# Gate multiplications of the attention phase moved into the next query stage in halves, and an early exponential

**Trace summary.** One profiled execution on the slowest core, in us unless ns is written; L12 is line 12 of the kernel. 1 busy time (PEld: TensorE's weight loads), 2 busy tenths in 40 slices (PEclk: granted clock), 3 DMA queues, 4 the chain that ended last, 5 costly groups with the idle time before them and its releaser, 6 DMA issues.

```text
span 2244.4 us, 32543 instructions; the slowest of 8 cores (2230.9 to 2244.4 us)
## 1 busy us (share of the span) xinstructions
PE 1846.1 (82%) x12788; PEld 1154.1 (51%) x12788; DVE 311.1 (14%) x897; ACT 547.4 (24%) x647; POOL 93.6 (4%) x92
## 2 busy tenths in 40 slices
PE   1055329999999999999999979999999767787883
PEld 0011004444444444447887758888888633454442
DVE  0001590000000000000000000000000056544223
ACT  0054000000001000000101000101111066798993
POOL 1011000000000000000000000000000000000000
PEclk7589559999999999999999989999999878999997
DMA  9999002455555555435350073444431257655315
GB/s 160 165 160 149 7 0 38 57 57 58 58 59 58 58 58 58 57 47 69 55 79 21 15 90 71 76 74 74 76 72 46 67 159 161 150 150 124 92 53 94
DMA packets 231000, 177.96 MB, mean 79 GB/s; under 512 B 123587, under 2 KB 219076, under 8 KB 226372
## 3 DMA queue, kind: packets, MB, share of 16 engines
q0 software_dynamic: 155408, 85.53, 32.3%
q1 hardware_dynamic: 73140, 73.57, 12.9%
q10 hardware_dynamic: 2304, 16.78, 2.2%
HBM read 194.27 MB, written 67.11 MB: 116 GB/s over the span
## 4 chain that ended last, share of the span: by engine, by line
PE 70%; DVE 8%; ACT 6%; DMA 5%; another core or an unknown queue 5%; issue 4%; DVEq 1%; SPq 0%; POOL 0%; ACTq 0%; POOLq 0%
PE psB L345 10%; PE psA L345 10%; PE pg L345 10%; PE pg L560 7%; PE psB L560 7%; PE psA L560 7%; ACT arena L760 6%; DMA arena<-xT 4%; PE pg L481 4%; PE psA L481 4%; PE psB L481 3%; PE pav L668 2%; DVE arena L303 2%; DVE arena L300 2%
## 5 line engine op out<-in xcount | busy, mean ns | idle before, releaser
L345 PE MATMUL pg<-arena,wstr 128*128 128x512 bf16 x1024 | 237.1, 388 | 68.5 <-DVE arena L303 68.5
L345 PE MATMUL psB<-arena,wstr 128*128 128x512 bf16 x1024 | 223.6, 379 | 0.0
L345 PE MATMUL psA<-arena,wstr 128*128 128x512 bf16 x1024 | 223.6, 379 | 0.0
L345 PEld LDWEIGHTS pg<-arena,wstr 128*128 128x128 bf16 x1024 | 100.8, 98 | 203.3 <-issue 87.4
L760 ACT ACTIVATE arena<-psA,konst 128x1024 bf16<-128x1024 f32 x160 | 178.3, 1114 | 65.9 <-PE psA L753 63.5
L760 ACT ACTIVATE arena<-psB,konst 128x1024 bf16<-128x1024 f32 x160 | 178.0, 1112 | 6.3 <-PE psB L753 4.7
L560 PE MATMUL pg<-wstr,arena 128*128 128x256 bf16 x1408 | 162.5, 275 | 14.1 <-DMA wstr<-bwT 14.1
L345 PEld LDWEIGHTS psA<-arena,wstr 128*128 128x128 bf16 x1024 | 100.2, 98 | 120.8
L345 PEld LDWEIGHTS psB<-arena,wstr 128*128 128x128 bf16 x1024 | 100.2, 98 | 120.8
L560 PEld LDWEIGHTS pg<-wstr,arena 128*128 128x128 bf16 x1408 | 139.0, 99 | 31.9 <-issue 14.5
L560 PE MATMUL psA<-wstr,arena 128*128 128x256 bf16 x1344 | 152.4, 273 | 0.0
(11 more groups left out here) (114 smaller groups left out, 1379.2 us busy)
## 6 DMA issues: line engine op xcount, KB each, us to landing
arena<-xT POOLq DMA_DIRECT2D x32, 512.0 KB, 24.1
wstr<-wqT POOLq DMA_DIRECT2D x16, 1024.0 KB, 15.4
wstr<-bwT POOLq DMA_DIRECT2D x8, 2048.0 KB, 19.3
gH<-vsb SPq DMA_DIRECT2D x128, 128.0 KB, 1.8
arena<-gH ACTq DMA_DIRECT2D x16, 1024.0 KB, 5.6
out<-arena POOLq DMA_DIRECT2D x16, 1024.0 KB, 15.9
Qs<-vsb SPq DMA_DIRECT2D x64, 128.0 KB, 1.9
wstr<-wkT POOLq DMA_DIRECT2D x8, 1024.0 KB, 14.8
```

Of the source, the lines that this page charges most:

```text
L345: em.emit("T", lambda E, pp=pp, sl=sl, ch=ch, ts=ts: nc.tensor.matmul(pp[:, :], wbuf[sl][:, ch * 128:(ch + 1) * 128], xnT[:, ch * T + ts * ...
```

**Timings so far.**

- time, median of 3 runs: 2245.48 us (2244.78 to 2250.08)
- profiled execution, time: 2245.94 us
- its span, slowest core (core 5): 2244.4 us; the cores 2230.9 to 2244.4
- mean granted TensorE clock, core 5: 0.921
- PE busy: 1846.1 us (82%)
- VectorE (DVE) busy: 311.1 us (14%)
- ScalarE (ACT) busy: 547.4 us (24%)
- GpSimd (POOL) busy: 93.6 us (4%)
- phase D on core 5: from about 1795 us to the end

**Reference program.**

```
def reference(x, Wq, bq, Wk, bk, Wv, bv, base_W, router_W, lora_A, lora_B):
    # x: (4, 2048, 4096) f32; 32 query heads, 16 KV heads, head size 128
    xn = _layernorm(x, axis=-1)
    # attention
    q = (xn @ Wq.T + bq); k = (xn @ Wk.T + bk); v = (xn @ Wv.T + bv)
    ...
    scores = jnp.einsum('bgkqd,bkld->bgkql', q, k) * SCALE      # SCALE = 1/sqrt(32)
    scores = jnp.where(causal, scores, -jnp.inf)
    w = jax.nn.softmax(scores, axis=-1)
    s = jnp.einsum('bgkql,bkld->bgkqd', w, v)
    ...
    # gate: base_W product plus top-2 of 8 LoRA experts of rank 16
    g = _silu(base + inc * SCALING)
    return x + s * g
```

**Change tried.**

- At the start of phase D ScalarE gets one more activation, an exponential of one column into an unused scratch tile. It waits for nothing.
- Each gate multiplication of 128 x 2048 becomes two of 128 x 1024. For stages 0 to 2 they are emitted one by one in units 2 to 9 of the next stage, behind the masks of the unit; for stage 3 all eight follow the last unit, as before. The accumulating DMA follows the second half of a block.
- The loads of the gate, issued by ScalarE, wait for counts that match the halves.

```diff
--- before.py
+++ after.py
@@ -578,6 +578,9 @@
                         waits=[fcnt(pname)], inc=("f_gst%d" % psl, 16))
 
         if "D" in PHASES:
+            em.emit("S", lambda E: nc.scalar.activation(
+                trow[:, 0:1], konst[:, 0:1], AF.Exp,
+                bias=konst[:, 0:1], scale=1.0))
             CBM_W = [("cbm", em.c("cbm")), ("cbu0", em.c("cbu0")),
                      ("cbu1", em.c("cbu1"))]
             B_ST = [("f_qkst0", 16 * use.get("qkst0", 0)),
@@ -636,7 +639,7 @@
             def emit_g(qs, qc):
                 w = []
                 if qs > 0:
-                    w.append(("dfin", 4 * (qs - 1) + qc + 1))
+                    w.append(("dfin", 8 * (qs - 1) + 2 * (qc + 1)))
                 elif qs == 0 and qc < 2:
                     w += G_ST
                 r0 = qs * 512 + qc * 128
@@ -688,6 +691,27 @@
                                ("dofq%d" % qc, 16 * max(0, qs - 1))],
                         inc=("f_" + pname, 1))
 
+            def emit_fin(qsf, qc, half, SEV):
+                r0 = qsf * 512 + qc * 128
+                c0 = qc * 2048 + half * 1024
+                w = SEV + [("dg%d" % qc, 16 * (qsf + 1)),
+                           ("dofq%d" % qc, 16 * qsf),
+                           ("dfin", em.c("dfin"))]
+                em.emit("V", lambda E, qsf=qsf, qc=qc, c0=c0, half=half:
+                        nc.vector.tensor_mul(
+                            s_slab[qsf % 2][:, c0:c0 + 1024],
+                            s_slab[qsf % 2][:, c0:c0 + 1024],
+                            g_slot[qc][:, half * 1024:(half + 1) * 1024]),
+                        waits=w, inc=("dfin", 1))
+                if half == 1:
+                    em.emit("P", lambda E, qc=qc, r0=r0, qsf=qsf: E.dma_start(
+                        out[r0:r0 + 128, :],
+                        s_slab[qsf % 2][:, qc * 2048:(qc + 1) * 2048],
+                        accum_op=ALU.add),
+                        waits=[("dfin", em.c("dfin")), ("dpre", 64)],
+                        inc=("dofq%d" % qc, 16))
+
+            fin_q = []
             kuse = {i: 0 for i in range(4)}
             quse = {i: 0 for i in range(8)}
             batch_ctr = 0
@@ -781,6 +805,8 @@
                             emit_vload(qs + 1)
                         if u in (4, 7, 10, 13):
                             emit_g(qs, (u - 4) // 3)
+                        if fin_q and 2 <= u <= 9:
+                            emit_fin(*fin_q.pop(0))
                         qh_ctr += 1
                     if u == 16:
                         for qc in range(4):
@@ -793,21 +819,13 @@
                         pend = ctx
                 SEV = [("f_pav0", em.c("f_pav0")), ("f_pav1", em.c("f_pav1")),
                        ("f_pg0", em.c("f_pg0")), ("f_pg1", em.c("f_pg1"))]
-                for qc in range(4):
-                    r0 = qs * 512 + qc * 128
-                    w = SEV + [("dg%d" % qc, 16 * (qs + 1)),
-                               ("dofq%d" % qc, 16 * qs),
-                               ("dfin", em.c("dfin"))]
-                    em.emit("V", lambda E, qc=qc, qs=qs: nc.vector.tensor_mul(
-                        s_slab[qs % 2][:, qc * 2048:(qc + 1) * 2048],
-                        s_slab[qs % 2][:, qc * 2048:(qc + 1) * 2048], g_slot[qc][:, :]),
-                        waits=w, inc=("dfin", 1))
-                    em.emit("P", lambda E, qc=qc, r0=r0, qs=qs: E.dma_start(
-                        out[r0:r0 + 128, :], s_slab[qs % 2][:, qc * 2048:(qc + 1) * 2048],
-                        accum_op=ALU.add),
-                        waits=[("dfin", em.c("dfin")), ("dpre", 64)],
-                        inc=("dofq%d" % qc, 16))
-                    out_ct += 1
+                if qs < 3:
+                    fin_q = [(qs, qc, half, SEV)
+                             for qc in range(4) for half in range(2)]
+                else:
+                    for qc in range(4):
+                        for half in range(2):
+                            emit_fin(qs, qc, half, SEV)
             em.emit("Y", lambda E: E.nop(),
                     waits=[("dofq%d" % qc, 64) for qc in range(4)])
 
```

**Forecast.** In the attention phase, 450 of 2244 us, exponentials, matmuls and masks were taken to hold one another, with VectorE not binding on average. Terms: 11.9 + 1.3 + 1 - 1 - 0.3 = 13 us saved, so 2232.5 us, range 2227 to 2239.5.

**Effect.** The edit hardly moved the run time (-0.17%).

The changed kernel takes 2243.84 us (median of 38 runs), the kernel before 2246.16 us (39 runs, the same chips). The ratio is 0.9983, 95% interval 0.9977 to 0.9989: 2.5 to 5 us faster, where 13 us were forecast. Both medians are over all executions, a few of which fell in a slower state of the chip (the cores of one die at a lower granted clock), and the ratio goes by the others alone. The profiled execution took 2242.14 us.

What follows compares the result with a forecast made beforehand.

Steps and rivals of the forecast that it cites:

- The block of multiplications holds up TensorE at a stage change: Attention phase, three stage changes: masks wait behind VectorE's 9.48 us of gate multiplications; removing TensorE's waits saves 11.9 us.
- The matmuls at a lower granted clock behind the first two waits: After the first two stage changes matmuls ran at half speed for some 3 to 5 us; shorter gaps return 1 us.
- The table load leaves the path: Start of the attention phase: the exponential's table is loaded while ScalarE has nothing to do, saving 1.3 us.
- The halves hide in VectorE's gaps: Units 2 to 9 of the next stage: about 1.15 us per half, nearly all hidden, 1 us added over 24 halves.
- The tail grows by 0.3 us: After the last unit: the same multiplications and last stores, but eight instructions for four, adding 0.3 us.
- The strongest way to a slower kernel: Each half delays its unit's masks or PSUM release by 1.15 us, 28 us over 24, about 2260 us; slower 0.03.
- The step that failed: Stage 1: output transfers spread over key and query loads at DMA share 0.76, making a smaller gain likelier; no size given.

**Why the prediction was right in direction and wrong in size.**

The main cause of the small gain: moving the gate multiplications also moved the output stores that hang on them, into the part of stage 1 (the second of the four query stages) where gates, keys, queries and values are loaded, and TensorE then waited for queries, 8.4 to 14.8 us on the eight cores. It cost 12.3 us of the stage (88.5 us with the stores, 76.2 us with them cut to 16 columns), and gave back most of what the change had won; the kernel became 0.17% faster, about 4 us, where 13 us had been forecast.

- *The block of multiplications holds up TensorE at a stage change: 5.63, 5.27 and about 1 us.* Right, and a little small. The three waits fell to 0.35, 0.50 and 0.61 us. With stage 0's stores cut to 16 columns in both kernels stage 1 went from 83.9 to 76.2 us, 7.7 us for the block; with these stores delayed to units 3 to 9 in both from 96.7 to 88.5, 8.2 us. Stage 2 fell by 6.4 us and stage 3 by 1.7 us. The matmuls at a lower granted clock behind the first two waits, priced at 1 us, are in these differences and weren't measured apart (from 1860 to 1885 us on core 5 the clock was 0.68 before and 1.00 after).
- *The table load leaves the path, 1.3 us.* Right: TensorE's wait for the first exponential fell from 2.10 to 0.82 us on core 5.
- *The halves hide in VectorE's gaps, 1 us in all.* Right: with the stores cut, stage 1 took 76.2 us with eight halves in its units, less than 83.8 minus the 5.63 us of the wait. The price of a half alone wasn't measured.
- *The tail grows by 0.3 us.* Too small for VectorE: four multiplications took 9.48 us, eight halves 10.53. It didn't show in the time from the last matmul to the end, 31.5 us before and 30.6 after.
- *The strongest way to a slower kernel: each half delays its unit by its full length.* It was the wrong rival. The danger was in the DMA engines.
- *The step that failed:* "A smaller gain is likelier than a larger one, since the transfers of the output spread over loads of keys and queries (DMA share 0.76 in stage 1)". The mechanism was named and got no term in the sum. The mean share of 0.76 made it look affordable; in order of time it was 0.88 from 1860 to 1885 us on core 5, while the stores ran at the start of the stage, and 0.83 from 1885 to 1915 us, behind them. With the stores issued 21 to 48 us behind the stage's first exponential, instead of 4 to 11 us, the first window had 0.37 and the second 0.99, and in the second keys, queries and values got 10.4% of the engines instead of 49.2%. That it is the place of the stores, and not the halves, the kernel before shows: with nothing but stage 0's stores delayed to units 3, 5, 7 and 9, its stage 1 grew from 83.8 to 96.7 us and the kernel by 0.54%. At the stage change the stores had cost nothing, for with them cut to 16 columns there stage 1 took 83.9 us: on core 5 the query loads issued up to 1858 us, four units ahead, had landed before the first store at 1862.44, the next were issued at 1879.18, and TensorE waited for none of them, so the stores ran in time that was free.
- *The load of values is not the culprit.* On core 5 it took 35 us to issue instead of 6, and on four of the cores the query load that TensorE waited longest for could be issued only behind it. But with it moved four units later stage 1 still took 87.6 us: TensorE then waited, on every core, for a query load issued ahead of the values, 11.90 us on core 5 for one that took 34.73 us to land. Gate loads moved to units 11 to 14 brought 3.6 us (84.9 us).
- *Why stage 1 alone.* The stores of the next two stages were spread in the same way, and no core waited for queries there. Loads are issued four units ahead, and a unit is longer: 6.7 us in stage 2 and 9.6 us in stage 3 (107.2 and 153.8 us by 16), against 4.8 us in stage 1 (76.2 by 16, with the stores cut). That the longer lead is the reason is argued, not tested.
- *Why the time gained less than the mean core.* The mean span fell by 6.5 us, the slowest core's by 3.8 us. Stage 1 took 83.0 to 84.3 us before and 85.1 to 92.6 us after: the new wait differs from core to core, and in this execution the core that ended last, core 1, had the longest stage 1 and also the longest stage 2 (109.7 us). Which core ends last changes from one execution to the next.

The Trainium skill ("DMA: Bandwidth & Descriptors", Queues, rings and completion order) says that each DMA engine goes round its queues packet by packet, a packet being a bundle of descriptors, typically 9 to 17. Such turns would give a queue of small transfers few bytes, and the bytes agree: from 1885 to 1915 us on core 5 the stores moved 3.27 MB, keys, queries and values 0.60 MB. The turns themselves no run here shows: what the profile counts as packets was 447 to 690 in this kernel, but 453 to 4661 with the gate loads moved to units 11 to 14, and no run changed the packet size.

**What to carry to other kernels.**

When work is moved off a critical engine, list the transfers that hang on it and where they will fall now: read the DMA share of the stage in order of time and by queue, not as a mean. A burst of large stores placed where the loads are already in hand can be free, and the same bytes a few units later can cost more than the stall that was removed (here 12.3 us for 7.7). If the multiplications are to be spread, the stores should be kept clear of the stage's loads, or the loads issued further ahead. The first was tried in part only (two halves to a unit, stage 1 at 87.0 us), the second not at all.

**What was not expected of the hardware.**

The same four stores of 1 MB cost stage 1 nothing when issued within 8 us at its start (83.9 us with them cut, 83.8 with them) and 12 to 13 us when issued over 27 us in its middle, 21 to 48 us behind its first exponential on core 5. The accumulating stores are dear for the engines: from 1885 to 1915 us on core 5 they used 60.7% of 16 engines for 3.27 MB, 89 engine-us per MB (0.607 x 16 x 30 / 3.27), and the gate loads 27.5% for 2.11 MB, 63 engine-us per MB. Such a figure holds for its company only: in the kernel before, with few stores in the same window, the gate loads took 44 engine-us per MB (0.194 x 16 x 30 / 2.10). The bytes don't tell of the crowding: both kernels moved 201 GB/s in that window, with the engines 83% busy before and 99% after. And a crowded queue holds its issuer: SyncE spent 35.37 us issuing four loads that had taken it 6.09 us.
